# Stacks of 96 rows loaded in two transfers, with each product's part stored on its own

**Profile.** The page is one execution under the profiler, slowest core; times in us unless marked ns, Lnnn a source line. Parts: engine busy times, 40 slices in busy tenths (PEclk is TensorE's granted clock), DMA queues, the critical chain, the costliest instruction groups (busy, mean ns, idle before and its releaser), DMA issues.

```text
span 1855.2 us, 25729 instructions
## 1 busy us (share of the span) xinstructions
PE 1573.1 (85%) x8384; PEld 662.4 (36%) x8384; DVE 1240.9 (67%) x3476; ACT 1089.8 (59%) x2167; POOL 588.4 (32%) x878
## 2 busy tenths in 40 slices
PE   3479798999889998899889998799879998799866
PEld 1223233443334333343334433343334432243232
DVE  2388587668866787568867687567866678567123
ACT  2126465656757476565757476575756566565733
POOL 3534144401534044411434035330444115220300
PEclk9679899999999999899999999899999999899978
DMA  2715724450374234560364323751344503700300
GB/s 84 125 45 88 128 69 84 78 98 13 119 109 78 53 95 79 88 109 13 119 88 84 68 51 94 97 115 15 110 82 78 78 13 119 102 24 0 100 18 23
DMA packets 84598, 140.57 MB, mean 76 GB/s; under 512 B 14192, under 2 KB 66544, under 8 KB 78320
## 3 DMA queue, kind: packets, MB, share of 16 engines
q1 hardware_dynamic: 84464, 138.92, 37.6%
HBM read 87.23 MB, written 50.86 MB: 74 GB/s over the span
## 4 chain that ended last, share of the span: by engine, by line
PE 55%; ACT 13%; DVE 9%; POOL 8%; DMA 8%; issue 6%; SPq 1%; ACTq 0%; POOLq 0%; DVEq 0%
PE ps L850 53%; ACT prob L623 6%; DMA QS<-q_parts_dram 5%; DVE ps L743 3%; POOL prob L516 2%; POOL raw L488 2%; DMA xn<-in_x 2%; ACT prob L676 1%; DVE oT L763 1%; POOL rot L496 1%; DVE mx L747 1%; ACT xn L597 1%; POOL parts L483 1%; ACT osb L615 1%; SPq L382 1%
## 5 line engine op out<-in xcount | busy, mean ns | idle before, releaser
L623 ACT ACTIVATE prob<-ps 128x512 f32<-128x512 f32 (+1 forms) x1280 | 643.9, 562 | 233.9 <-PE ps L850 228.8
L743 DVE CUSTOM_DVE_ANT_0 ps<-ps,mask 128x128 f32<-128x128 f32 (+3 forms) x1024 | 479.6, 516 | 311.1 <-PE ps L850 308.6
L850 PE MATMUL ps<-KS,QS 96*128 96x512 bf16 (+3 forms) x1536 | 459.6, 340 | 121.1 <-DMA QS<-q_parts_dram 68.7
L516 POOL TENSOR_SCALAR_AFFINE_SELECT prob<-prob 128x256 f32<-128x256 f32 (+1 forms) x384 | 198.4, 520 | 964.0 <-ACT prob L623 963.7
L850 PE MATMUL ps<-QS,KS 99*128 99x512 bf16 (+3 forms) x1536 | 442.0, 337 | 55.3 <-ACT prob L623 39.9
L747 DVE TENSOR_REDUCE mx<-ps 128x1 f32<-128x512 f32 x512 | 324.7, 683 | 92.2 <-PE ps L850 90.9
L850 PE MATMUL ps<-prob,V 128*32 128x512 f32 (+3 forms) x3072 | 326.0, 512 | 30.6 <-ACT osb L615 18.5
L850 PEld LDWEIGHTS ps<-KS,QS 96*128 96x128 bf16 x1536 | 144.4, 99 | 484.1 <-DVE mx L743 164.7
L850 PEld LDWEIGHTS ps<-QS,KS 99*128 99x128 bf16 x1536 | 143.4, 99 | 247.0 <-ACT prob L623 150.5
L850 PE MATMUL ps<-oT,w_s 128*128 128x512 f32 x384 | 187.4, 611 | 0.0
L850 PE MATMUL ps<-prob,w_s 64*128 64x256 f32 (+2 forms) x576 | 166.4, 483 | 14.4 <-ACT prob L676 9.1
(11 more groups left out here) (86 smaller groups left out, 1461.5 us busy)
## 6 DMA issues: line engine op xcount, KB each, us to landing
KS<-k_parts_dram SPq DMA_DIRECT2D x192, 128.0 KB, 7.9
QS<-q_parts_dram SPq DMA_DIRECT2D x192, 128.0 KB, 8.7
q_parts_dram<-parts SPq DMA_DIRECT2D x32, 384.0 KB, 2.6
k_parts_dram<-parts SPq DMA_DIRECT2D x32, 384.0 KB, 2.6
heads_dram<-osb SPq DMA_DIRECT2D x24, 512.0 KB, 3.4
xn<-in_x SPq DMA_DIRECT2D x8, 1024.0 KB, 8.3
res<-in_x SPq DMA_DIRECT2D x8, 1024.0 KB, 6.7
out_y<-res SPq DMA_DIRECT2D x8, 1024.0 KB, 5.6
```

Source lines behind the costliest of these rows:

```text
L516: g.affine_select(out=block_in, in_=block_in, compare_op=ALU.is_ge, fill=0.0, base=0, pattern=[[0, 2], [0, n], [1, P]], channel_multiplier ...
L623: a.activation(prob[:, buffer(b, step, pair), h % 2, 0:w], ps[:, s_bank(n), 0:w], ACT.Exp, scale=float(D) ** -0.5).then_inc(s_free, 1)
L743: v.tensor_tensor_reduce(out=bank, in0=bank, in1=mask[:, off:off + w], scale=1.0, scalar=NEG, op0=ALU.add, op1=ALU.max, accum_out=mx[:, g ...
L850: return t_.matmul(dst, lhsT, rhs, start=first, stop=last)
```

**Timings so far.**

- median of three runs: 1856.4 us
- the profiled execution's own time: 1857.05 us
- its span: 1855.2 us
- TensorE matmuls (PE): 1573.1 us busy, 85%
- VectorE (DVE): 1240.9 us busy, 67%
- ScalarE (ACT): 1089.8 us busy, 59%
- GpSimd (POOL): 588.4 us busy, 32%
- mean granted TensorE clock: 0.946
- DMA: 140.57 MB in 84598 packets, mean 76 GB/s

**Reference program.**

```python
qkv = x @ Wqkv                      # x: layer norm of the input, (8, 1024, 256)
q, k = rope(q), rope(k)             # 16 heads, D = 16
att = einsum('bhqd,bhkd->bhqk', q, k) * D ** -0.5
att = softmax(where(causal, att, -inf), axis=-1)
x = x0 + (att @ v) @ Wo + bo
gf = global_net(mean(layernorm(x), axis=1))
out = layernorm(x)
for _ in range(3):
    tf = coupling_net(out)          # 256 -> 256 -> 128 -> 64 -> 1
    out = out + (0.1 + range * (0.7 * gf + 0.3 * tf - 0.5) * 2) * twist(out)
x = x + out
```

**Change tried.** The part lists are put in another order, and both DRAM tensors of parts get one slot for each of the six products instead of one for each of the three parts. `store_parts` writes each unit's parts into the six slots with three transfers (bands of three, two and one product); the first band of the queries and the like bands read one part several times. `load_stack` then loads a whole stack of 96 rows by one transfer for the keys and one for the queries, both at the first of its former three ticks; row `6 d + m` of a stack holds dimension `d` of product `m`. The bias additions on GpSimd, two each in ticks 35 to 38, stand in ticks 37 (three), 38 (two) and 39 (three). The maxima of the first four units of a head are written straight into the tile that is turned, which has two buffers now, so that their copy falls away; VectorE waits for the turn of two groups before.

```diff
--- before.py
+++ after.py
@@ -26,8 +26,11 @@
 NEG = -1.0e30
 
 
-Q_PARTS = [0, 0, 1, 1, 0, 2]
-K_PARTS = [0, 1, 0, 1, 2, 0]
+Q_PARTS = [0, 0, 0, 1, 1, 2]
+K_PARTS = [0, 1, 2, 0, 1, 0]
+
+BANDS = [(0, 3), (3, 5), (5, 6)]
+STORED = 16 * len(BANDS)
 ROWS = D * len(Q_PARTS)
 ROWS_S = ROWS + 3
 
@@ -157,7 +160,9 @@
 
 STATS, AGGR, RSTD = {20: range(3), 21: range(3, 6), 22: range(6, 8)}, 23, 24
 APPLY = {25: range(1), 26: range(1, 3), 29: range(3, 5), 32: range(5, 7), 33: range(7, 8)}
-OUT_STORE, RES_LOAD, BO = 29, 32, 35
+OUT_STORE, RES_LOAD = 29, 32
+
+BO = {37: range(3), 38: range(3, 5), 39: range(5, 8)}
 
 LN2_RSTD, LN2_APPLY = {10: 0, 14: 1}, {11: 0, 12: 2, 16: 4, 17: 6}
 
@@ -192,8 +197,8 @@
         def sem(name):
             return ctx.enter_context(nc.semaphore(name))
 
-        q_dram = nc.dram_tensor("q_parts_dram", (3, NG, D, HG, T), BF16, kind="Internal").ap()
-        k_dram = nc.dram_tensor("k_parts_dram", (3, NG, D, HG, T), BF16, kind="Internal").ap()
+        q_dram = nc.dram_tensor("q_stack_dram", (len(Q_PARTS), NG, D, HG, T), BF16, kind="Internal").ap()
+        k_dram = nc.dram_tensor("k_stack_dram", (len(K_PARTS), NG, D, HG, T), BF16, kind="Internal").ap()
         o_dram = nc.dram_tensor("heads_dram", (H, 32, T), F32, kind="Internal").ap()
         r_dram = nc.dram_tensor("recip_dram", (H, T), F32, kind="Internal").ap()
 
@@ -230,8 +235,8 @@
         V = sb("V", [P, 2, TB, H, 32])
         QS = sb("QS", [ROWS_S, NG, HG, T], BF16)
         KS = sb("KS", [ROWS_S, NG, HG, T], BF16)
-        mx = sb("mx", [P, 2, HG, NU])
-        mt = sb("mt", [P, HG, TB])
+        mx = sb("mx", [P, 2, HG, NU - 4])
+        mt = sb("mt", [P, 2, HG, TB])
         shf = sb("shf", [HG * TB, 2, P])
         shp = sb("shp", [HG * TB, 3, P], BF16)
         prob = sb("prob", [P, NP, 2, CW])
@@ -366,21 +371,25 @@
 
             def store_parts(b, u):
                 which, tile, c = rope_tile(u)
-                dram = (q_dram, k_dram)[which]
+                dram, part_of = ((q_dram, Q_PARTS), (k_dram, K_PARTS))[which]
                 sp.wait_ge(rp_p1, 8 * b + u + 1)
                 sp.wait_ge(rp_p2, 8 * b + u + 1)
-                dst = dram[:, 2 * tile:2 * tile + 2, :, :, c * CW:(c + 1) * CW]
-                sp.dma_start(dst.rearrange("p g d j t -> (g d j) p t"), parts[:, u % 2]).then_inc(p_st[u % 2], 16)
-
-            def load_stack(b, g, bands):
+                for first, last in BANDS:
+                    dst = dram[first:last, 2 * tile:2 * tile + 2, :, :, c * CW:(c + 1) * CW]
+                    if part_of[first] == part_of[last - 1]:
+                        src = parts[:, u % 2, part_of[first]].unsqueeze(1).to_broadcast([P, last - first, CW])
+                    else:
+                        src = parts[:, u % 2, part_of[first]:part_of[last - 1] + 1]
+                    sp.dma_start(dst.rearrange("m g d j t -> (g d j) m t"), src).then_inc(p_st[u % 2], 16)
+
+            def load_stack(b, g):
                 if live(b - 1):
                     sp.wait_ge(s_mm, exp_at(b - 1, NS * g + NS - 1, HG - 1))
                 for n in range(2):
-                    sp.wait_ge(p_st[n], 16 * (4 * b + 2 * (g // 2 + 1)))
-                for m in bands:
-                    for stack, dram, part in ((KS, k_dram, K_PARTS[m]), (QS, q_dram, Q_PARTS[m])):
-                        sp.dma_start(stack[D * m:D * (m + 1), g, :, :].rearrange("d j t -> d (j t)"),
-                                     dram[part, g].rearrange("d j t -> d (j t)")).then_inc(stk[g], 16)
+                    sp.wait_ge(p_st[n], STORED * (4 * b + 2 * (g // 2 + 1)))
+                for stack, dram in ((KS, k_dram), (QS, q_dram)):
+                    sp.dma_start(stack[0:ROWS, g, :, :].rearrange("r j t -> r (j t)"),
+                                 dram[:, g].rearrange("m d j t -> d m (j t)")).then_inc(stk[g], 16)
 
             def shift(b, g):
                 sp.wait_ge(p_ord, (NG * b + g + 1) * 4)
@@ -428,8 +437,8 @@
                 if u is not None and live(b + NEXT):
                     store_parts(b + NEXT, u)
                 for first, whose, g in STACKS:
-                    if first <= t < first + 3 and live(b + whose):
-                        load_stack(b + whose, g, (2 * (t - first), 2 * (t - first) + 1))
+                    if t == first and live(b + whose):
+                        load_stack(b + whose, g)
                 if t == OUT_STORE and live(b + PAST):
                     store_out(b + PAST)
                 if t == RES_LOAD and live(b):
@@ -522,9 +531,9 @@
                     split_shift(*turned)
                 if live(b) and t % NS in DIAG:
                     causal(b, t)
-                if live(b) and BO <= t < BO + TB // 2:
+                if live(b) and t in BO:
                     pool.wait_ge(r_ld, 16 * (b + 1))
-                    for n in (2 * (t - BO), 2 * (t - BO) + 1):
+                    for n in BO[t]:
                         g.tensor_tensor(res[:, n], res[:, n], bo_s[:], ALU.add).then_inc(r_bo, 1)
                 if live(b + PAST) and t in LN2_RSTD:
                     c = LN2_RSTD[t]
@@ -585,7 +594,7 @@
                 if u is not None:
                     act.wait_ge(rp_rot, 8 * b + u + 1)
                     if 4 * b + u // 2 > 0:
-                        act.wait_ge(p_st[u % 2], 16 * (4 * b + u // 2))
+                        act.wait_ge(p_st[u % 2], STORED * (4 * b + u // 2))
                     a.activation(parts[:, u % 2, 0], rot[:, u % 2], ACT.Copy).then_inc(rp_p0, 1)
                 u = rope_unit(t, PART1)
                 if u is not None:
@@ -737,20 +746,22 @@
                 g, j, u = n // AG, n % HG, n % AG // HG
                 i, c, w = UNITS[u]
                 off = CW + P - w
+                dst = mt[:, g % 2, j, u:u + 1] if u < 4 else mx[:, g % 2, j, u - 4:u - 3]
+                if n % AG == 0 and g >= 2:
+                    dve.wait_ge(m_T, g - 1)
                 dve.wait_ge(a_mm, n + 1)
                 bank = ps[:, n % 3, 0:w]
                 if i // 4 == c:
                     v.tensor_tensor_reduce(out=bank, in0=bank, in1=mask[:, off:off + w], scale=1.0,
                                            scalar=NEG, op0=ALU.add, op1=ALU.max,
-                                           accum_out=mx[:, g % 2, j, u:u + 1]).then_inc(a_free, 1)
+                                           accum_out=dst).then_inc(a_free, 1)
                 else:
-                    v.tensor_reduce(out=mx[:, g % 2, j, u:u + 1], in_=bank, axis=AX.X, op=ALU.max)\
+                    v.tensor_reduce(out=dst, in_=bank, axis=AX.X, op=ALU.max)\
                         .then_inc(a_free, 1)
                 if n % AG == AG - 1:
                     m = mx[:, g % 2]
                     dve.wait_ge(a_free, n + 1)
-                    v.tensor_copy(mt[:, :, 0:4], m[:, :, 0:4])
-                    v.tensor_tensor(mt[:, :, 4:8], m[:, :, 4:8], m[:, :, 8:12], ALU.max).then_inc(m_rdy, 1)
+                    v.tensor_tensor(mt[:, g % 2, :, 4:8], m[:, :, 0:4], m[:, :, 4:8], ALU.max).then_inc(m_rdy, 1)
 
             def heads(b, t):
                 for n, (half, q, _, at) in enumerate(PARTS):
@@ -919,7 +930,8 @@
             def turn_maxima(b, g):
                 bank7_free()
                 pe.wait_ge(m_rdy, NG * b + g + 1)
-                t_.transpose(ps[0:HG * TB, 7, 0:P], mt[:].rearrange("p j t -> p (j t)"), ident[:]).then_inc(m_T, 1)
+                t_.transpose(ps[0:HG * TB, 7, 0:P], mt[:, g % 2].rearrange("p j t -> p (j t)"), ident[:])\
+                    .then_inc(m_T, 1)
                 bank7["m_cp"] = NG * b + g + 1
 
             def units(k):
@@ -932,7 +944,7 @@
                 g, j, u = n // AG % NG, n % HG, n % AG // HG
                 i, c, w = UNITS[u]
                 if n % AG == 0:
-                    pe.wait_ge(stk[g], 16 * 2 * len(Q_PARTS) * (n // AB + 1))
+                    pe.wait_ge(stk[g], 16 * 2 * (n // AB + 1))
                 if n >= 3:
                     pe.wait_ge(a_free, n - 2)
                 mm(ps[:, n % 3, 0:w], QS[0:ROWS, g, j, i * P:(i + 1) * P],
```

**Effect.** Faster: a run takes 3.2% less time than it did.

The changed kernel takes 1795.2 us (median of four runs, 1791.5 to 1797.9) against 1855.3 us of the kernel before in the same comparison: a ratio of 0.9675, 95% interval 0.9652 to 0.9697. The profiled execution took 1797.89 us, with a span of 1796.1 us.

What follows compares the result with a forecast made beforehand. TensorE was taken to bound the kernel, idling at each batch's fifth step for head group 2's stack. Seven times 4 us (28), filling 3 and maxima copies about 1 gave 32 us less, 1824; predicted 1826 us, range 1804 to 1852.

Steps and rivals of the forecast that it cites:

- the wait at the fifth step: TensorE waits there in each batch for the stack of head group 2: 68.7 us in eight waits, 47.3 us without the filling.
- the transfers rather than their issue: At the fifth step, the strip loads' transfers set TensorE's wait; strips of 16 partitions alone move 123 GB/s with engines full.
- reach over partitions: In stack loads, 96 rows reach many more partitions at once, so 1.57 MB need 7.9 us instead of 12.8.
- The stack then lands 4.9 + 2.0 - 1.5 - 2.1, 3.3 us earlier, up to 5 us: Stack of head group 2: landing 3.3 us earlier, up to 5 us where the last part isn't held up.
- The 2.0 us: Stack load issued at once gets ahead of two transfers of 0.26 MB each that ran among the strips: about 2 us.
- The 4.9 us: Stack load drains faster at about 200 GB/s: 7.9 us instead of 12.8 for its 1.57 MB.
- I take about 200 for it: Assumed GB/s of a 96-row stack transfer, from 200 GB/s seen as the load of x into 128 partitions takes over.
- The doubled store: A part's store grows from 384 to 768 KB, delaying the stack by about 1.5 us.
- The bias additions: Three at tick 39 stand before the last part and delay the stack by 2.1 us, 0.7 us each.
- The maxima copies: Counted in the sum as about 1 us saved.
- The filling: Filling of the pipeline, with the longest wait of 21.4 us: 3 us saved.
- The strongest way to slower: 96 rows still drain at 123 GB/s; later parts and reciprocal broadcast cost 3 us in seven batches: 1877 us; slower 0.11.

**Why the prediction was right in its cause and wrong in its size.**

The main cause of the 60 us is that a transfer whose 16 packets in flight go to 16 neighbouring partitions moves about half as fast as one whose packets are spread over the stack's 96: a packet of 8 KB takes 1.06 us instead of 0.46 to 0.53 us. The kernel before with only the destination rows spread took 1792.0 us instead of 1857.6 us in its comparison; the changed kernel with its stacks loaded by strips of 16 neighbouring rows again took 1856.8 us, and 1799.3 us when those same strips were spread over every sixth partition. TensorE's wait for the stack of head group 2 at the fifth step (tick 5) of batches 1 to 7, 47.3 us in all, is thereby nearly gone: 3.7 us are left.

By the Trainium skill, page "SBUF — State Buffer", section "Door 1: The DMA port swizzle (why `[64,N]` ≈ `[32,N]`)", four neighbouring partitions share one of 16 ports, so 16 neighbours reach four. An estimate from the 435 GB/s that the page "DMA: Bandwidth & Descriptors" gives for 16 ports (section "Where 436 GB/s comes from") is 109 GB/s for four. The traces show 115 to 137 GB/s in windows full of such strips, the most where other transfers run among them. That is 6 to 26% above the estimate, so they agree roughly. No run here varied the number of ports in finer steps.

Point by point:

- *What bounds it.* The prediction named the wait at the fifth step, the transfers rather than their issue as its cause, and the reach over partitions as what changes. All three held. Issuing all strips at once without spreading them gave only 11 us.
- *The step that failed: "The stack then lands 4.9 + 2.0 - 1.5 - 2.1, 3.3 us earlier, up to 5 us", taken as 4 us in each of seven batches.* Both terms of the gain were too small. By the DMA records the packets of this stack take 17.9 us from the first to the last before (mean of seven batches) and 6.9 us after, 11.0 us less where the sum had 6.9. The 2.0 us were for getting ahead of two other transfers: with all strips issued at once and none spread, the packets took 13.2 us, 4.7 us less than before. The 4.9 us were for the rate, by "I take about 200 for it"; that figure came from a window of the filling in which another load was taking over, and 1.57 MB in 6.9 us are 229 GB/s, which leaves 6.3 us. The two don't simply add up: strips spread but still issued over three steps brought the stack 16.6 us after the start of its batch, as good as the 16.2 us of the changed kernel, against 24.0 us before. So the stack lands 7.8 us earlier, and the idle time at the fifth step vanished instead of shrinking by about 4 us. Seven batches gave 43.5 us of idle time (47.2 us by the trace, less the 3.7 us left in the last), not 28.
- *The term that was missing.* The prediction's sum has no term for the clock. The fifth step shortened by 50.3 us (of 59.1 us between the two profiled executions), 6.8 us more than the idle time taken away. The kernel before ran at a mean clock of 0.58 for the 5.7 us behind its idle time, the one after at 1.00. That the clock is all of the 6.8 us was not tried by itself.
- *What stood against it.* The doubled store was sized well. In the changed kernel with the bias additions put back, the first load of this stack is issued 1.2 us later after the start of a batch than before (means of seven, 6.4 and 5.2 us), nearly all of it the issue of the last part's store, which takes SyncE 1.55 us as three transfers and 0.37 us as one; 1.5 us were predicted. It hardly matters now: the kernel with spread strips and single stores is 3 us faster than the changed one, within their runs' spread.
- *The bias additions*, charged with 2.1 us a batch, delay that load by another 1.6 us, to 8.0 us. That costs nothing that the medians can tell: put back, the kernel took 1794.6 us against 1795.2 us. The 3.7 us of wait left in the last batch of the changed kernel's profile were absent with the additions put back. *The maxima copies* were worth nothing that the ticks show, against 1 us.
- *The filling*, for which 3 us were counted, can't be settled from the profiled execution of the changed kernel, whose first stack was used at 77.5 us against 76.7 us. Its first rotary projections ran slowly, with matmuls of one form at 0.63 us instead of 0.38 us, and the first store of parts came 4 us later. That this was the lower clock is likely but not shown, as the profile's clock rows begin only at 45.0 us. In the changed kernel with the bias put back, whose filling is the same and whose matmuls there took 0.38 us, the first stack was used at 72.1 us and batch 0 starts 2.6 us earlier than before, at 133.0 us.
- *The strongest way to slower* was wide transfers that still drain at 123 GB/s, at 1877 us. It did not come about, but it was a near thing: with the rows in the other order, the same two wide transfers moved 122 to 125 GB/s through six engines, and the kernel took 1870.0 us.

**What to carry to other kernels.**

Look at the rate of each kind of transfer in windows in which the DMA engines are full, and at the duration of its packets: where one kind moves half of what another does, ask which partitions its concurrent packets write. If the order of rows on chip is free, as it is for the rows of a contraction, a stride in the destination spreads them, and costs no byte. A wider transfer isn't faster by itself: its slowest dimension has to deal it out to all sixteen engines.

**What the runs showed of the hardware.**

- The slow strips slow down others. In the DMA records of the kernel before, packets of 2 KB (the broadcast of reciprocals among them) that started while eight or more packets of the strips were in flight took 0.27 us in the median, and 0.084 us while none was. In the changed kernel they take 0.084 us in both cases.
- The issue of a strip takes SyncE 0.42 us with neighbouring rows and 0.59 us with spread rows (medians of 192 each). Twelve spread strips are therefore bound by issue, at 208 GB/s, and two wide transfers aren't (0.60 us each). It didn't matter here.
- A transfer of 96 rows whose source has six entries in its slowest dimension is carried by six engines, 16 entries by sixteen (a DMA share of 0.37, and six packets in flight, against up to sixteen). The Trainium skill, page "DMA: Bandwidth & Descriptors", section "Why a DMA increments its semaphore by 16 and not by 1", states the rule: the largest number up to 16 that divides the slowest dimensions of both sides. The traces agree, with 6 for 96 and 6. The six took 0.32 us for 8 KB, less than the median of any kernel in which sixteen shared the work (0.46 us at the least).
